# A decoder on eight cores: a new order of the calls on every engine, identity matmuls between them, and one added tiny activation

### What is the reference?

```python
def reference(x, ctx, ...):                       # x (32, 128, 128), ctx (32, 128, 96), fp32
    x = _layernorm(x + _L0_attn_ref(x, ...))       # rotary, 16 heads, no softmax: (q k^T / sqrt(8)) v
    x = _layernorm(x + _L0_xattn_ref(x, ctx, ...)) # 16 heads, softmax over the context, then relu MLP 128-256-128
    x = _layernorm(x + _L0_ffn_ref(x, ...))        # 8 linear experts, the 2 best per token, gates by softmax
    x = _layernorm(x + _L1_attn_ref(x, ...))       # state space scan, 16 states: h = barA * h + inp; y = h c + Dp u
    x = _layernorm(x + _L1_xattn_ref(x, ctx, ...)) # one head, softmax, keys and values from the context
    x = _layernorm(x + _L1_ffn_ref(x, ...))        # q, k, v by three hard trees of 16 leaves, then softmax attention
    return x
```

### What was edited?

No call of the computation is removed or altered. The lists of calls are rearranged on TensorE, VectorE, ScalarE and GpSimd. TensorE's list gets 35 calls of `fill`, a 128x128 fp32 matmul of the identity with itself, without waits, into a part of a bank that holds nothing at that time: 13 in the first attention, 13 around the scan of half 0 and the MLP of half 1, 9 around the attention of layer five of half 0. `WARM` goes from 9 to 11. ScalarE's list gets one call of `load_functions`, an exponential of one column; it stands between `ssm_decay(1, 13)` and `ssm_decay(1, 14)`.

```diff
-WARM = 9
+WARM = 11
...
+        warm = sb("warm", [128, 1])
...
+            def fill(h, i, at):
+
+                MM(P[h][i][:, at:at + 128], ident, ident, start=True, stop=True)
+
...
 # TensorE
-            warm_up(); turn(0, 0); turn(1, 0); attn0_qkv(0); attn0_qkv(1); attn0_kv(0); attn0_mix(0); ctx_hk(0)
-            ctx_hv(0); attn0_out(0); ctx_ak(0); ctx_av(0); attn0_kv(1); ctx_mk(0); attn0_mix(1); ctx_hk(1); ctx_hv(1)
-            turn(0, 1); fold_expert(0, 0); heads_q(0); fold_expert(0, 1); scores(0, 0); scores(0, 1); attn0_out(1)
+            warm_up(); turn(0, 0); fill(0, 3, 0); fill(0, 3, 0); fill(1, 3, 0); fill(0, 3, 0); fill(0, 3, 0)
+            attn0_qkv(0); fill(1, 3, 0); turn(1, 0); attn0_qkv(1); fill(0, 3, 0); fill(0, 3, 0); fill(1, 3, 0)
+            fill(1, 3, 0); fill(0, 3, 0); attn0_kv(0); fill(1, 3, 0); attn0_mix(0); ctx_hk(0); ctx_hv(0); attn0_out(0)
+            fill(1, 3, 0); ctx_ak(0); attn0_kv(1); ctx_av(0); ctx_mk(0); attn0_mix(1); ctx_hk(1); ctx_hv(1)
+            attn0_out(1); turn(0, 1); fold_expert(0, 0); heads_q(0); fold_expert(0, 1); ctx_ak(1); scores(0, 0)
...
-            ssm_state(0, 0); values(1, 1); ssm_state(0, 1); ssm_state(0, 2); ssm_state(0, 3); mlp_in(1)
-            ssm_state(0, 4); ssm_state(0, 5); ssm_state(0, 6); mlp_out(1); ssm_state(0, 7); ssm_out(0, 0)
-            ssm_out(0, 1); turn(1, 2); ssm_out(0, 2); moe_logits(1); moe_experts(1, 0); moe_experts(1, 1)
-            moe_experts(1, 2); turn(0, 4); moe_experts(1, 3); att_scores(0, 0); att_turn(0, 0); att_out(0, 0)
-            turn(1, 3); ssm_in(1); turn(0, 5); tree_nodes(0); tree_hidden(0, 0); ssm_inp(1); tree_hidden(0, 1)
+            fill(1, 3, 256); fill(1, 3, 256); ssm_state(0, 0); fill(1, 3, 256); fill(1, 3, 256); fill(1, 3, 256)
+            ssm_state(0, 1); ssm_state(0, 2); values(1, 1); ssm_state(0, 3); ssm_state(0, 4); fill(1, 3, 256)
+            fill(1, 3, 256); fill(1, 3, 256); fill(1, 3, 256); fill(1, 3, 256); ssm_state(0, 5); fill(1, 3, 256)
+            fill(1, 3, 256); mlp_in(1); ssm_state(0, 6); mlp_out(1); ssm_state(0, 7); fill(1, 3, 256); ssm_out(0, 0)
+            ssm_out(0, 1); ssm_out(0, 2); turn(1, 2); moe_logits(1); moe_experts(1, 0); moe_experts(1, 1)
+            moe_experts(1, 2); turn(0, 4); moe_experts(1, 3); att_scores(0, 0); fill(0, 1, 256); fill(0, 1, 256)
+            fill(0, 1, 256); fill(0, 1, 256); att_turn(0, 0); fill(0, 1, 256); fill(0, 1, 256); att_out(0, 0)
+            fill(0, 1, 256); fill(0, 1, 256); turn(1, 3); fill(0, 1, 256); ssm_in(1); turn(0, 5); tree_nodes(0)
...
 # VectorE
-            ln_stats(0, 0); ln_aggr(0); attn0_mask(1); normalize(0, 0); ctx_values(1); q_rows(0); score_max(0, 0)
-            score_shift(0, 0); score_max(0, 1); score_shift(0, 1); attn0_sum(1); ln_stats(1, 0); score_max(0, 2)
+            ln_stats(0, 0); attn0_mask(1); ln_aggr(0); normalize(0, 0); ctx_values(1); attn0_sum(1); ln_stats(1, 0)
+            ln_aggr(1); q_rows(0); score_max(0, 0); score_shift(0, 0); score_max(0, 1); score_shift(0, 1)
...
 # ScalarE
+            def load_functions():
+
+                act.wait_ge(warm_set, 1)
+                A(warm[:], xo[0][:, 0:1], ACT.Exp)
...
-            ssm_decay(1, 13); tree_relu(0, 8); ssm_decay(1, 14); ssm_decay(1, 15); tree_relu(0, 10); tree_copy(0, 0)
+            tree_relu(0, 8); ssm_decay(1, 12); ssm_decay(1, 13); load_functions(); ssm_decay(1, 14); ssm_decay(1, 15)
...
 # GpSimd
-            attn0_cos(0); attn0_res(0); attn0_cos(1); attn0_res(1); ctx_blocks(0); ctx_blocks(1); zeros_late()
-            heads_res(0); heads_res(1); zero_starts(); ssm_start(0); ssm_acc(0, 0); ssm_acc(0, 1); ssm_acc(0, 2)
+            attn0_cos(0); zeros_late(); attn0_res(0); attn0_cos(1); ctx_blocks(0); attn0_res(1); heads_res(0)
+            ctx_blocks(1); ssm_start(0); zero_starts(); ssm_acc(0, 0); ssm_acc(0, 1); ssm_acc(0, 2); ssm_acc(0, 3)
```

More of the change, by code:

```diff
@@ L550, in _ @@
-            fold_expert(0, 3); scores_turn(0, 2); scores(0, 4); ctx_av(1); scores_turn(0, 3); ctx_mk(1); scores(0, 5)
-            scores_turn(0, 4); values(0, 0); turn(1, 1); scores(0, 6); scores_turn(0, 5); scores(0, 7)
-            fold_expert(1, 0); scores_turn(0, 6); heads_q(1); fold_expert(1, 1); scores_turn(0, 7); scores(1, 0)
-            values(0, 1); scores(1, 1); scores_turn(1, 0); scores(1, 2); mlp_in(0); fold_expert(1, 2); mlp_out(0)
-            fold_scan(); scores_turn(1, 1); scores(1, 3); fold_step(); fold_expert(1, 3); scores_turn(1, 2)
@@ L555, in _ @@
-            scores(1, 4); turn(0, 2); scores_turn(1, 3); moe_logits(0); moe_experts(0, 0); moe_experts(0, 1)
-            moe_experts(0, 2); moe_experts(0, 3); scores(1, 5); scores_turn(1, 4); values(1, 0); scores(1, 6)
-            turn(0, 3); scores_turn(1, 5); ssm_in(0); scores(1, 7); scores_turn(1, 6); ssm_inp(0); scores_turn(1, 7)
-            ssm_state(0, 0); values(1, 1); ssm_state(0, 1); ssm_state(0, 2); ssm_state(0, 3); mlp_in(1)
-            ssm_state(0, 4); ssm_state(0, 5); ssm_state(0, 6); mlp_out(1); ssm_state(0, 7); ssm_out(0, 0)
@@ L565, in _ @@
[L565 to L589, removed]
@@ new lines, in _ @@
+            attn0_qkv(0); fill(1, 3, 0); turn(1, 0); attn0_qkv(1); fill(0, 3, 0); fill(0, 3, 0); fill(1, 3, 0)
+            fill(1, 3, 0); fill(0, 3, 0); attn0_kv(0); fill(1, 3, 0); attn0_mix(0); ctx_hk(0); ctx_hv(0); attn0_out(0)
+            fill(1, 3, 0); ctx_ak(0); attn0_kv(1); ctx_av(0); ctx_mk(0); attn0_mix(1); ctx_hk(1); ctx_hv(1)
+            attn0_out(1); turn(0, 1); fold_expert(0, 0); heads_q(0); fold_expert(0, 1); ctx_ak(1); scores(0, 0)
+            ctx_av(1); ctx_mk(1); scores(0, 1); scores_turn(0, 0); scores(0, 2); fold_expert(0, 2); scores_turn(0, 1)
@@ new lines, in _ @@
+            scores(0, 3); fold_expert(0, 3); scores_turn(0, 2); scores(0, 4); scores_turn(0, 3); turn(1, 1)
+            scores(0, 5); scores_turn(0, 4); values(0, 0); scores(0, 6); scores_turn(0, 5); scores(0, 7)
+            fold_expert(1, 0); scores_turn(0, 6); heads_q(1); fold_expert(1, 1); scores_turn(0, 7); scores(1, 0)
+            scores(1, 1); values(0, 1); scores_turn(1, 0); scores(1, 2); fold_expert(1, 2); scores_turn(1, 1)
+            mlp_in(0); scores(1, 3); mlp_out(0); fold_scan(); fold_expert(1, 3); fold_step(); scores_turn(1, 2)
@@ new lines, in _ @@
+            scores(1, 4); turn(0, 2); moe_logits(0); moe_experts(0, 0); moe_experts(0, 1); moe_experts(0, 2)
+            moe_experts(0, 3); scores_turn(1, 3); scores(1, 5); scores_turn(1, 4); values(1, 0); scores(1, 6)
+            scores_turn(1, 5); turn(0, 3); scores(1, 7); ssm_in(0); scores_turn(1, 6); ssm_inp(0); scores_turn(1, 7)
+            fill(1, 3, 256); fill(1, 3, 256); ssm_state(0, 0); fill(1, 3, 256); fill(1, 3, 256); fill(1, 3, 256)
+            ssm_state(0, 1); ssm_state(0, 2); values(1, 1); ssm_state(0, 3); ssm_state(0, 4); fill(1, 3, 256)
@@ new lines, in _ @@
+            fill(0, 1, 256); fill(0, 1, 256); turn(1, 3); fill(0, 1, 256); ssm_in(1); turn(0, 5); tree_nodes(0)
+            tree_hidden(0, 0); ssm_inp(1); tree_hidden(0, 1); tree_mask(0, 0); tree_mask(0, 1); tree_sel(0)
+            ssm_state(1, 0); tree_leaves(0, 0); tree_hidden(0, 2); tree_mask(0, 2); tree_leaves(0, 1)
+            tree_hidden(0, 3); tree_mask(0, 3); ssm_state(1, 1); tree_leaves(0, 2); tree_hidden(0, 4); ssm_state(1, 2)
+            tree_mask(0, 4); tree_leaves(0, 3); tree_hidden(0, 5); tree_mask(0, 5); tree_leaves(0, 4)
@@ new lines, in _ @@
+            tree_hidden(0, 6); ssm_state(1, 3); tree_mask(0, 6); tree_leaves(0, 5); tree_hidden(0, 7); tree_mask(0, 7)
+            ssm_state(1, 4); tree_leaves(0, 6); tree_hidden(0, 8); tree_mask(0, 8); tree_leaves(0, 7); ssm_state(1, 5)
+            tree_hidden(0, 9); tree_mask(0, 9); tree_leaves(0, 8); tree_hidden(0, 10); ssm_state(1, 6)
+            tree_mask(0, 10); tree_leaves(0, 9); tree_hidden(0, 11); tree_mask(0, 11); tree_leaves(0, 10)
+            tree_hidden(0, 12); ssm_state(1, 7); tree_mask(0, 12); tree_leaves(0, 11); tree_hidden(0, 13)
@@ new lines, in _ @@
+            tree_mask(0, 13); ssm_out(1, 0); ssm_out(1, 1); ssm_out(1, 2); tree_leaves(0, 12); tree_hidden(0, 14)
+            tree_mask(0, 14); tree_leaves(0, 13); tree_hidden(0, 15); tree_mask(0, 15); tree_leaves(0, 14)
+            tree_hidden(0, 16); tree_mask(0, 16); turn(1, 4); tree_leaves(0, 15); tree_hidden(0, 17); att_scores(1, 0)
+            tree_mask(0, 17); tree_leaves(0, 16); tree_hidden(0, 18); tree_mask(0, 18); tree_leaves(0, 17)
+            att_turn(1, 0); att_scores(0, 1); tree_hidden(0, 19); tree_mask(0, 19); att_out(1, 0); tree_leaves(0, 18)
@@ new lines, in _ @@
+            tree_hidden(0, 20); tree_mask(0, 20); tree_leaves(0, 19); tree_hidden(0, 21); tree_mask(0, 21)
+            tree_leaves(0, 20); att_turn(0, 1); tree_hidden(0, 22); turn(1, 5); tree_mask(0, 22); tree_leaves(0, 21)
+            tree_nodes(1); tree_hidden(1, 0); tree_hidden(1, 1); tree_mask(1, 0); tree_mask(1, 1); tree_sel(1)
```

(97 more changed lines are left out.)

35 lines of the change are left out of this document (6 added, 29 removed).

### Where does the old version spend its time?

The page is one execution under the profiler, slowest core; times in us unless marked ns, Lnnn a source line. Parts: engine busy times, 40 slices in busy tenths (PEclk is TensorE's granted clock), DMA queues, the critical chain, the costliest instruction groups (busy, mean ns, idle before and its releaser), DMA issues.

```text
span 194.9 us, 3728 instructions; the slowest of 8 cores (188.4 to 194.9 us)
## 1 busy us (share of the span) xinstructions
PE 165.2 (85%) x1054; PEld 118.0 (61%) x1054; DVE 120.6 (62%) x301; ACT 74.0 (38%) x187; POOL 34.3 (18%) x42
## 2 busy tenths in 40 slices
PE   6496589999999959947899558998999999999970
...
DVE  0069748758876884897865954599864443312344
...
PEclk9859999999999996985558965799999999999997
...
## 3 DMA queue, kind: packets, MB, share of 16 engines
...
## 4 chain that ended last, share of the span: by engine, by line
PE 60%; DVE 19%; issue 13%; ACT 3%; DMA 2%; DVEq 1%; POOL 1%; SPq 0%; ACTq 0%; POOLq 0%
PE bank L516 10%; PE bank L334 7%; PE bank L534 6%; PE bank L462 4%; PE bank L542 4%; PE bank L378 3%; PE bank L342 3%; DVE experts L841 3%; DVE ln_r L789 3%; PE bank L522 3%; DMA pack_attn_in<-in_attn_in 2%; DVE experts L848 2%; DVE attn_room L676 2%; PE bank L259 2%; PE bank L354 2%
## 5 line engine op out<-in xcount | busy, mean ns | idle before, releaser
L516 PE MATMUL bank<-xT,trees 128*128 128x256 f32 x96 | 29.0, 386 | 0.0
L884 DVE TENSOR_SCALAR experts<-bank,pack_scan 128x256 f32<-128x256 f32 x24 | 11.6, 481 | 18.5 <-PE bank L522 18.2
L841 DVE TENSOR_TENSOR_SCAN experts<-experts,bank 128x512 f32<-128x512 f32 x16 | 19.3, 1214 | 2.1 <-PE bank L439 1.8
L1079 ACT ACTIVATE experts<-pt,abase,aslope 128x254 f32<-128x254 f32 x32 | 17.7, 592 | 6.9 <-DVE experts L841 6.8
L1106 ACT ACTIVATE experts<-bank,pack_scan 128x256 f32<-128x256 f32 x24 | 11.3, 472 | 23.6 <-PE bank L522 23.5
L534 PE MATMUL bank<-experts,trees 128*128 128x256 f32 x64 | 19.8, 391 | 0.5 <-DVE experts L884 0.5
L1197 POOL TENSOR_TENSOR pt<-pt,experts 128x512 f32<-128x512 f32 x12 | 15.2, 1267 | 28.1 <-DVE experts L848 28.1
L516 PEld LDWEIGHTS bank<-xT,trees 128*128 128x128 f32 x96 | 17.4, 194 | 2.7 <-issue 0.8
L334 PE MATMUL bank<-kblk,qrow 128*128 128x512 f32 x32 | 16.9, 613 | 0.5 <-DVE qrow L710 0.5
L998 ACT ACTIVATE pt<-bank 128x512 f32<-128x512 f32 x16 | 9.5, 596 | 14.4 <-PE bank L354 7.9
L715 DVE TENSOR_REDUCE mx<-bank 128x4 f32<-128x512 f32 x16 | 10.9, 684 | 4.5 <-PE bank L334 4.4
...
## 6 DMA issues: line engine op xcount, KB each, us to landing
...
```

The costliest lines, as they stand in the source:

```text
L516: MM(P[h][k % 2][:, 0:T], fw1[:, f, c, :], xT[h][:], start=True, stop=False)
L841: V.tensor_tensor_scan(hs[h][p % 2], bara[h][p % 2], P[h][p % 2][:], 0.0, ALU.mult, ALU.add).then_inc(hs_ready[h], 1)
L884: V.tensor_scalar(hid[h][k % 4], P[h][k % 2][:, 0:T], fb1[:, k:k + 1], 0.0, ALU.add, ALU.max).then_inc(hid_dve[h], 1)
L1079: A(by_seq(bara[h][p % 2][:, i * T:(i + 1) * T])[:, :, 1:], by_seq(sp[h])[:, :, 1:], ACT.Exp, scale=aslope[:, n:n + 1], bias=abase[:, n:n ...
```

### What were the times without the change?

| | before |
|---|---|
| time, median of 3 (all) | 195.48 us (195.48, 195.0, 196.43) |
| profiled execution, span of its slowest core (core 6) | 194.9 us |
| spans of the eight cores in it | 188.4 to 194.9 us |
| TensorE matmuls busy | 165.2 us, 85% |
| VectorE busy | 120.6 us, 62% |
| ScalarE busy | 74.0 us, 38% |
| chain that ended last | PE 60%, DVE 19%, issue 13%, ACT 3% |

### What was expected?

TensorE's half clock after waits was taken as the recoverable loss; gains of 3, 4, 1 to 1.5 and about 1 us made some 9 us, not all expected to come. Forecast 187.3 us, range 183.5 to 192.5; faster by over 1%: 0.87.

### What happened to the run time?

The kernel now needs 3.9% less time.

The changed kernel takes 187.2 to 187.4 us (187.37 and 187.16) where the kernel before takes 194.8 to 196.4 us: a ratio of 0.9608, with a 95% interval of 0.9534 to 0.9682, 3.9% faster. In three further executions of the changed kernel (198.5 to 201.0 us) two or all four cores of one die ran at a mean clock of 0.84 to 0.87; these are not part of the ratio.

The account below looks back on a forecast made before the run.

Parts of the forecast that it names:

- The rival: For the changed kernel without fillers: the new order shortens the chain, the fillers only ride along, 187 to 189.5 us.
- The tiny exponential: Late in ScalarE's list: brings no table load forward and costs some tenths where ScalarE has slack.
- The products ahead of the second scan: From 116 us TensorE is nearly full at half clock for about 8 us; full clock halves it, 4 us.
- The sum at the end of the scan: 24 instructions carry the end of the scan, about 6 us at half clock; full clock gives back 3 us.
- The first attention: TensorE full at half clock at 10 to 13 us; gain 1 to 1.5 us, as VectorE takes over behind it.
- The MLP inside the scan: Full clock for the MLP inside the scan gives about 1 us.
- The second way to the number: Core 4, clock 0.053 higher, is 6.5 us shorter; about 0.96 on the slowest core would put it near 187.5 us.
- the new order at 0 to 1 us: The rearranged call order by itself, apart from the fillers, gains 0 to 1 us.
- The costs: A filler is two instructions, about 0.25 us at full clock, 0.5 us at half; 35 fit the waits.
- The slower way out: Fillers fail to hold the clock, take 17 us of TensorE, a fifth ahead of ready work: 199 us.

### Why was the prediction right, and which terms were off?

**The cause: the fillers keep TensorE at 2.4 GHz through most of its waits. Some 6 of the 8 us are theirs, and about 2 us are the new order's, which show only where the clock is held.** The prediction said that the time lost lies where the granted clock stands at half, that this follows waits of TensorE, and that identity matmuls in these waits prevent it; it forecast 187.3 us, and 187.2 to 187.4 us were measured. With all 35 fillers taken out and the new order kept, the kernel took 195.4 us, beside 195.2 us before. With 35 fillers put into the old order it took 190.8 us, with 49 it took 188.8 us (beside 196.2 us before). The rival, that the order brings the gain and the fillers ride along, is refuted by the first of these runs. The tiny exponential was taken out only together with the order, so no run shows its share alone.

The Trainium skill, TensorE: Matmul & The Clock Gate, section "HAM oscillation — how this bites in real kernels", describes the same pattern for a kernel that waits for transfers: the array throttles down in the wait, and the next block of matmuls begins cold. The trace agrees with it for waits for VectorE and ScalarE: without fillers the clock of core 0 is 0.62, 0.50 and 0.52 in the three stretches of 5 us from 105 us on, around waits of 2.21 us for ScalarE and 1.31 us for VectorE; with them it is 1.00.

**The sum was met in total, but partly by luck.** The prediction added 4, 3, 1 to 1.5 and 1 us for four places, some 9 us. On the slowest core these places gave 3.5, 2.1, 0.7 and 0.1 us, together 6.4 us; a stretch that the sum left out gave 2.5 us and closed the gap. Between the same points of the work, before against after:
- The products ahead of the second scan, nearly full at half clock from 116 us: forecast 4 us, measured 3.5 us (9.30 to 5.83 us, clock 0.56 to 1.00). All of it is TensorE's busy time (8.68 to 5.21 us). It did not halve: part of the stretch had full clock before, and two instructions of 256 columns went from 1.06 to 0.59 us. The 0.62 us of waits stayed.
- The sum at the end of the scan: forecast 3 us. Its 24 instructions went from 5.9 to 3.3 us, eight of them from 2.05 to 1.13 us, but the stretch up to the next layer shrank by only 2.1 us (18.21 to 16.07 us). At its end, behind the product of the softmax's output, TensorE waits 0.87 us for a normalization by VectorE where it waited 0.53 us before, and needs 2.00 us to the next turn where it needed 1.20 us.
- The first attention: forecast 1 to 1.5 us, measured 0.7 us to its first product of values and keys, ahead of which TensorE waits 1.59 us for VectorE's rotation. Without the early fillers the kernel took 188.1 us, 0.9 us more by the times. One core of that run stood at 0.50 from 10 to 20 us and ended at 186.7 us, another at 1.00 ended at 185.0 us.
- The MLP inside the scan: forecast 1 us, measured 0.1 us on the slowest core. It lost its clock there, with 0.81 at 75 to 84 us, and so did four others of the eight. Behind three fillers TensorE waits 1.26 us for VectorE; core 0 has the same wait, 1.25 us, and held 1.00. It went through the stretch in 16.3 us, the slowest core in 17.9 us, as long as before.
- The stretch left out is the attention and experts from 15 to 77 us (64.1 to 61.6 us). The core before lost its clock in it, 0.79 at 70 to 75 us, behind a wait of 1.90 us for the normalization. The new order won this without the fillers: with all of them out, the stretch takes 61.4 to 61.6 us on all eight cores, at 1.00 from 65 to 75 us. As an estimate, 1.1 of the 2.5 us are the clock and 1.4 the order: with the old order and 49 fillers the four cores that lost no clock up to this point take 63.0 to 63.1 us. Two cores that had lost some before take 61.9 and 62.3 us, and why stays open.

The second way to the number compared two cores, and put 187.5 us at a clock of 0.96 on the slowest core. The direction holds, the sizes do not: that clock was 0.982 and that span 185.8 us. The estimate was one of spans, and a time is 1.5 to 1.6 us more.

**The step that was mis-sized: the new order at 0 to 1 us.** Alone it changes nothing in the time of the slowest core (195.4 against 195.2 us): it leads by 1.4 us or more at the first scan state and loses the lead to half clock behind it. Under a full clock it is worth about 2 us: two cores at 1.00 up to 180 us, the one with the old order and 49 fillers, the other of the changed kernel, end at 186.3 and 184.0 us, and 2.2 us of that are there at the end of the scan. The 14 fillers more are not the reason: the stretches in which they stand take as long (3.03 us ahead of the turn, 17.0 us for the scan) as in kernels with the old order that lack them. The order also made do with 35 fillers, where the old order with 35 still lost its clock at 70 and at 90 us and held it there with 49.

**The costs were about as forecast.** The prediction put a filler at 0.25 us at full clock; ten instructions, five fillers, take 1.28 us. With the fillers the stretch to the first scan state takes 61.6 to 61.7 us, without them 61.4 to 61.6 us, so that up to there they delay the chain by some 0.2 us. The slower way out, fillers that fail to hold the clock and stand ahead of ready work, did not come: behind the four fillers before the softmax's turn TensorE still waits for 1.32 us. The tiny exponential took 0.19 us at 128.8 us, late in ScalarE's list. It pre-loads nothing: ScalarE's only table load is still in front of its first copy, 1.28 us behind the first transposes, on the way of the first attention.

**The slowest core counts.** Before, the cores spread from 188.4 to 194.9 us with clocks of 0.896 to 0.950, as each loses its clock at another time; after, from 183.6 to 185.8 us. The best core gained 4.8 us, the slowest 9.1 us. Between the medians of the cores it is 5.1 us. A change that takes the losses away gains more in this metric than in the median of the cores.
